# Query and key parts stored once in DRAM, the repeated part of each stack made on loading

### What is the reference?

```python
q = _proj_heads(in_features, q_proj_weight, h)
k = _proj_heads(in_features, k_proj_weight, h)
v = _proj_heads(in_features, v_proj_weight, h)
scores = jnp.einsum('bhqd,bhkd->bhqk', q, k) / sqrt(d_k) + mask
attn = jax.nn.softmax(scores, axis=-1)
out = jnp.einsum('bhqk,bhkd->bhqd', attn, v)
```

### Which lines change?

High and low parts are stored once, as 32 rows a head, so a block has eight stores and no longer twelve. A stack is loaded by two transfers and no longer one: 32 rows (high, low) into neighbouring slots, and 16 rows (high) again into the slot that is left. A unit has eight stack loads and no longer four, of the same bytes in sum.

```diff
-STACK_LOADS = 4
+STACK_LOADS = 8
...
-        STORES = DC * (len(Q_SLOTS) + len(K_SLOTS))
+        STORES = 4 * DC
...
-                    for m, slots in enumerate((Q_SLOTS, K_SLOTS)):
+                    for m in range(2):
                         to = io["qk"][m, b * BT // SEQ].rearrange("(c g) p s r t -> c r (g p s) t", c=DC)
-                        for wanted, part, done in ((0, qk_hi, hi_ok), (1, qk_lo, lo_ok)):
+                        for n, (part, done) in enumerate(((qk_hi, hi_ok), (qk_lo, lo_ok))):
                             for c in range(DC):
                                 sp.wait_ge(done, 4 * b + DC * m + c + 1)
-                                for row, slot in enumerate(slots):
-                                    if slot == wanted:
-                                        sp.dma_start(to[c, DH * row:DH * row + DH, :, t0:t0 + BT],
-                                                     part[:, j, DC * m + c].bitcast(F32)).then_inc(parts_out[j], 16)
+                                sp.dma_start(to[c, DH * n:DH * n + DH, :, t0:t0 + BT],
+                                             part[:, j, DC * m + c].bitcast(F32)).then_inc(parts_out[j], 16)
...
 def load_stacks(eng, io, g, b, Q, K, sem):
 
-    for m, stack in enumerate((Q, K)):
+    for m, (stack, slots) in enumerate(((Q, Q_SLOTS), (K, K_SLOTS))):
+        pair = DH * slots.index(1) - DH
+        alone = (pair + 2 * DH) % STACK_ROWS
         for side in range(2):
             src = io["qk"][m, b, bass.ds(g, 1)].rearrange("o p s r t -> s r (o p) t")[side]
             at = HALF * side
-            eng.dma_start(stack[at:at + STACK_ROWS].bitcast(F32), src).then_inc(sem, 16)
+            eng.dma_start(stack[at + pair:at + pair + 2 * DH].bitcast(F32), src).then_inc(sem, 16)
+            eng.dma_start(stack[at + alone:at + alone + DH].bitcast(F32), src[0:DH]).then_inc(sem, 16)
...
-    io["qk"] = scratch("qk_stacks", (2, BATCH, GROUPS, 2, 2, STACK_ROWS, SEQ), F32)
+    io["qk"] = scratch("qk_parts", (2, BATCH, GROUPS, 2, 2, 2 * DH, SEQ), F32)
```

### Where does the old version spend its time?

One profiled execution on the slowest core, in us unless ns is written; L12 is line 12 of the kernel. 1 busy time (PEld: TensorE's weight loads), 2 busy tenths in 40 slices (PEclk: granted clock), 3 DMA queues, 4 the chain that ended last, 5 costly groups with the idle time before them and its releaser, 6 DMA issues. The chain is left out here.

```text
span 1814.9 us, 30860 instructions
## 1 busy us (share of the span) xinstructions
PE 1610.9 (89%) x10249; PEld 1109.6 (61%) x10250; DVE 946.8 (52%) x1826; ACT 958.7 (53%) x1528; POOL 449.5 (25%) x496
## 2 busy tenths in 40 slices
PE   7859999999999948998569999999579976997998
PEld 5633333333333327887458888888468976896887
DVE  6523543635445447777743333333376555756784
ACT  5449999999999924444422222222133434333332
POOL 0001111111121112555522222222144003001664
PEclk9969999999999968999889999999789988998999
DMA  8982415514523047211411111111302010000001
GB/s 272 265 260 39 67 36 88 89 33 70 95 47 55 18 134 261 88 60 46 142 53 52 49 49 52 52 46 52 107 24 94 1 59 0 1 1 4 24 27 44
DMA packets 79455, 134.18 MB, mean 74 GB/s; under 512 B 11600, under 2 KB 45904, under 8 KB 76208
## 3 DMA queue, kind: packets, MB, share of 16 engines
q1 hardware_dynamic: 72360, 111.86, 23.9%
q0 software_dynamic: 6992, 20.95, 3.6%
HBM read 74.63 MB, written 58.14 MB: 73 GB/s over the span
## 5 line engine op out<-in xcount | busy, mean ns | idle before, releaser
L713 ACT ACTIVATE probs<-ps_s 128x1024 f32<-128x1024 f32 (+3 forms) x640 | 511.9, 941 | 10.5 <-PE ps_s L763 7.0
L780 PE MATMUL ps_o<-probs,V 128*17 128x512 f32 (+3 forms) x2560 | 292.6, 536 | 0.3 <-POOL probs L701 0.3
L701 POOL TENSOR_SCALAR_AFFINE_SELECT probs<-probs 128x512 f32<-128x512 f32 x128 | 83.3, 653 | 440.4 <-ACT probs L713 438.5
L1445 DVE COPY slot_hT<-ps_hT 128x512 f32<-128x512 f32 x71 | 49.1, 691 | 193.5 <-PE ps_hT L1488 193.5
L763 PEld LDWEIGHTS ps_s<-Q_even,K_even 50*128 50x128 f32 x640 | 55.7, 186 | 137.3 <-ACT probs L713 119.9
L1498 PE MATMUL ps_slot_y<-we_out,slot_hT 128*128 x568 | 134.6, 380 | 1.4 <-DVE slot_hT L1445 0.9
L763 PE MATMUL ps_s<-Q_even,K_even 50*128 50x512 f32 (+3 forms) x640 | 124.7, 445 | 12.0 <-DMA Q_even<-shift_parts 11.3
L1978 POOL TENSOR_TENSOR h_lo<-h,h_hi 128x512 fp32r<-128x512 f32 x64 | 89.5, 1416 | 182.4 <-DVE h L2024 182.4
L763 PEld LDWEIGHTS ps_s<-Q_odd,K_odd 50*128 50x128 f32 x640 | 55.1, 183 | 123.8 <-ACT probs L713 116.4
L763 PE MATMUL ps_s<-Q_odd,K_odd 50*128 50x512 f32 (+3 forms) x640 | 123.1, 439 | 0.4
L1403 POOL DMA_INDIRECT routed_rows<-slot_y,home_row x71 | 69.4, 977 | 178.5 <-ACT slot_y L1422 173.8
(11 more groups left out here) (280 smaller groups left out, 3969.9 us busy)
## 6 DMA issues: line engine op xcount, KB each, us to landing
qk_stacks<-qk_hi SPq DMA_DIRECT2D x64, 256.0 KB, 3.9
slot_rows<-slots_in SPq DMA_DIRECT2D x71, 128.5 KB, 2.0
qk_stacks<-qk_lo SPq DMA_DIRECT2D x32, 256.0 KB, 4.0
Q_odd<-qk_stacks SPq DMA_DIRECT2D x8, 768.0 KB
K_odd<-qk_stacks SPq DMA_DIRECT2D x8, 768.0 KB
Q_even<-qk_stacks SPq DMA_DIRECT2D x6, 768.0 KB
K_even<-qk_stacks SPq DMA_DIRECT2D x6, 768.0 KB
X<-x SPq DMA_DIRECT2D x8, 512.0 KB, 4.4
```

The lines of the kernel that those rows point to most:

```text
L701: pool.affine_select(out=block_of, in_=block_of, compare_op=ALU.is_ge, fill=0.0, base=0, pattern=[[0, HG], [1, P]], channel_multiplier=-1) ...
L713: act.activation(probs[:, at % PROB_BUFS, 2 * p:2 * p + 2, off:BT], ps_s[:, s % SCORE_BUFS, :, off:BT], ACT.Exp).then_inc(exp_ok, 1)
L780: last = pe.matmul(ps_o[32 * h:32 * h + DH + 1, s % 2, off:BT], k["V"][:, group, SEQ_TILES * b + t, h, :], probs[:, at % PROB_BUFS, h, off ...
L1445: dve.tensor_copy(hT[:, :, :], ps_h[:, :, :]).then_inc(hT_ok, 1)
```

### What were the times without the change?

| what | value |
|---|---|
| median of three runs | 1818.01 us |
| the profiled execution: its own time, its span | 1816.74 us, 1814.9 us |
| TensorE matmul busy | 1610.9 us (89%) |
| ScalarE busy | 958.7 us (53%) |
| VectorE busy | 946.8 us (52%) |
| DMA over the span | 134.18 MB, 74 GB/s |
| stores of high parts in DRAM | 64 of 256 KB |
| stores of low parts in DRAM | 32 of 256 KB |

### Faster or slower?

The kernel needs nearly the same time, 0.25% less.

The changed kernel takes 1812.12 us, the median of 20 runs (1807.80 to 1818.02), against 1817.03 us before (20 runs, 1812.06 to 1820.62). The ratio is 0.9975, with a 95% interval from 0.9966 to 0.9984: by the ratio 4.5 us faster, by the medians 4.9, where 15.5 us were forecast. The profiled execution took 1812.82 us, with a span of 1811.0 us; 125.79 MB moved, 8.39 MB less.

What follows compares the result with a forecast made beforehand. TensorE was taken to set the projection's pace, with the DMA engines nearly full. Idle 14 us, plus 2 to 3 us half-clock, plus 1 us last stores, less 2 us stall gave about 15.5 us gained: 1802.5 us, range 1797 to 1812.

Steps and rivals of the forecast that it cites:

- the stall that the change was to remove: Projection stage: ScalarE waits 15.98 us for block 4's stores, TensorE idles 14.03 us; at most 2 us expected to stay.
- ScalarE's wait for the stores of block 4: Projection stage: 15.98 us until block 4's stores leave qk_hi at 93.25 us; TensorE's 14 idle us behind it should go.
- fewer stores leave the DMA engines room: Projection stage: eight stores a block send 2.1 MB in place of 3.1 MB, about 6.7 us at 313 GB/s.
- block 4's stores land near 77 us: Projection stage: with both queues sharing the engines evenly, block 4's stores land about when ScalarE began to wait.
- what stays of the stall: Projection stage: at most 2 us of the stall expected to remain, subtracted from the gain.
- the loads take about 15 us: First attention unit's loads, beside the projection's stores: bytes unchanged, about 15 us at 210 GB/s.
- the loads would start at 62 or 63 us: First attention unit's loads: issued by GpSimd from 62 or 63 us in place of 64.86 us.
- the half-speed stretch after the hole: Projection after the stall: half clock until about 102.6 us; 6 us of such work give back 2 to 3 us.
- the last stores come about 1 us earlier: End of projection: last stores, issued at 114.03 us after four key stores in place of two, come about 1 us earlier.
- attention takes nothing back: Attention after projection: it follows in sequence and later loads have a whole unit of slack, so the gain stays.
- The way to the other side: First unit's split loads use DMA engines worse, the stall stays whole: about 1820 us; chance of slower 0.03.
- The rest of the sum: Projection stage: 14 us idle, 2 to 3 us half-clock, about 1 us last stores, less 2 us stall: about 15.5 us.

### Why was the prediction wrong?

The main cause of the measured outcome: the stall that the change was to remove stayed, because the stores of the fourth-to-last block (block 4 of 0 to 7) starve behind the first attention unit's loads. While both run, the DMA engines serve about as many packets of one queue as of the other, here with loads in packets of 8 KB as with loads in packets of 4 KB. From 75 to 80 us of the changed kernel each queue got 124 packets, which were 0.76 MB of loads in runs of 8 KB and 0.23 MB of stores in runs of 2 KB. With those loads cut into four times as many transfers of 2 KB runs, and nothing else changed, the stores moved 0.59 MB in that stretch beside 0.77 MB of loads, ScalarE's wait for them fell from 12.53 to 0.98 us, and the kernel took 0.9923 of the time before, where the change alone takes 0.9975. This rule agrees with the Trainium skill, page "DMA: Bandwidth & Descriptors", section "Queues, rings and completion order": an engine goes round the queues it has work for and takes a whole packet from one before it turns to the next. The 9 to 17 descriptors that the page calls typical for a packet are not what the profile counts as one here, which is a single run of the store or of the uncut load; in these packets the turns are near one to one.

Point by point:

- That ScalarE's wait for the stores of block 4, with TensorE idle behind it, is where time can be gained: right. With the first unit's loads put off until all stores have landed, the wait and the hole were gone and the last stores were issued at 94.48 us in place of 108.94.
- That fewer stores leave the DMA engines room: right. Their share from 50 to 60 us fell from 0.96 to 0.73. The room was of no use where it was wanted, because stores beside the loads are paced by the loads' packets and not by the room.
- "If the two queues share the engines evenly, block 4's stores land near 77 us": this is the step that failed. They shared evenly by packets, so the stores got under a quarter of the bytes, and ScalarE waited until 89.70 us. I had put 2 us for what stays of the stall; 12.53 us stayed of 15.98, and of TensorE's 14.03 idle us, which were all to go, 10.57 stayed. The row that could have warned me was in the trace before the change: from 75 to 80 us, 110 packets of either queue, with 0.77 MB and 0.22 MB.
- That the loads take about 15 us, 3.1 MB at 210 GB/s: misread. The 210 GB/s were those of both queues together. The loads moved 0.76 MB in 5 us, about 152 GB/s, and took some 25 us from their issue at 61.55 us to their last data in 86 to 87 us. So even an equal split of the bytes would not have brought 77 us: at half of the 198 GB/s that both queues moved from 75 to 80 us, I estimate 21 us for block 4's 2.1 MB, from 62 to about 83 us.
- That the loads would start at 62 or 63 us: right (61.55 us, from 64.86). This is where most of the real gain lies: the loads start 3.3 us earlier, end about 3 us earlier, and TensorE restarts 3.55 us earlier. That the kernel would get faster at all, forecast with a chance of 0.92, came true this way and not by the stall's removal, so it owes more to luck than to the reasoning.
- That the half-speed stretch after the hole would go with it, giving back 2 to 3 us: wrong with the step above. The granted clock was 0.55 from 90 to 100 us, after TensorE had stood idle for 10.57 us; before it was 0.50, after 14.03 us. With the loads cut and no such hole it was 0.95 in that stretch.
- That the last stores come about 1 us earlier since there are fewer of them: right in kind and near in size. From TensorE's restart to the last issue it was 17.4 us before and 15.9 after, 1.5 us less. With 3.55 us and 0.5 us in the landing and the stage's end, this makes the 5.55 us by which attention starts earlier.
- That attention takes nothing back: right, the stage behind it starts 5.55 us earlier too.
- The way to the other side, that loads of 32 and 16 rows use the engines worse and the stall stays: the stall did stay, but not for that reason. With the loads split in this way and the stores left as they were, the kernel took 1.0000 of the time before (0.9988 to 1.0012).
- The rest of the sum was near. With the stall gone, in the kernel with the cut loads, attention began 14.5 us earlier than before (120.92 to 106.45), and the four runs took 1805.22 us against 1818.33 before: 13.1 us less, where 15.5 were forecast for the change alone.

What stays open: how much of what the cut loads gave came from the smaller packets and how much from the additional signals, which take turns as well, wasn't separated. Why attention began only 8.9 us earlier there than in the changed kernel, when TensorE was done with the projection 13.57 us earlier, isn't shown. Whether a kernel with twelve stores a block would run through if no loads stood beside them wasn't tried. What part of the 4.9 us between the medians belongs to the variation of later stages can't be told from one profile of each.

### What carries over to other kernels?

When two queues use the DMA engines at once, count packets and bytes of each in a stretch where both are busy; here a queue of short runs got only the share that its packets' size gave it beside a queue of long ones. Before cutting the bytes of a starved queue, look at the packet size of the one beside it: here shorter runs of the loads, put on top of the change, took the ratio from 0.9975 to 0.9923. And a transfer that nobody waits for, as these loads, can still decide when a buffer comes free that somebody does wait for.

### What did the runs show of the hardware?

Loads in shorter runs weren't slower. In the changed kernel they moved 0.76 MB from 75 to 80 us, in packets of 8 KB; with its first unit's loads cut into runs of 2 KB they moved 0.77 MB, in packets of 4 KB, while the total of both queues rose from 198 to 272 GB/s. A packet of a store took longer the larger its neighbours were. By share and count, with 5 us of 16 engines, or 80 us, to share, it is 33.6% for 124 packets (signals among them), 217 ns each, beside 8 KB; 42.2% for 324, 104 ns, beside 4 KB; and 100.1% for 977, 82 ns, with no loads, from 90 to 95 us of the changed kernel, where the stores alone moved 356 GB/s:

```profile
DMA packets 977, 1.78 MB, mean 356 GB/s; under 512 B 108, under 2 KB 108, under 8 KB 977
...
q1 hardware_dynamic: 977, 1.78, 100.1%
```

What holds a store's packet up isn't shown.

Runs of 2 KB on GpSimd's queue travelled two to a packet: 768 packets carried the 3.15 MB of the cut loads. The same page of the Trainium skill, "DMA: Bandwidth & Descriptors", says in its section "SWDGE vs HWDGE vs iDMA" that such a packet is preferably 4,096 B or less. The cut loads agree with that; the uncut loads don't, they ran in packets of 8 KB, one for each run.

The loads need most of the engines' time even alone. In the changed kernel with the first unit's loads put off until all stores had landed, no store ran beside them; from 105 to 110 us its DMA view shows 0.88 MB at a share above 1:

```profile
DMA packets 149, 0.88 MB, mean 175 GB/s; under 512 B 42, under 2 KB 42, under 8 KB 42
...
q0 software_dynamic: 149, 0.88, 114.1%
```
